# Reordering the first attention loop and the end of the expert stage in a two-layer transformer kernel

**Trace summary.** The page is one execution under the profiler, slowest core; times in us unless marked ns, Lnnn a source line. Parts: engine busy times, 40 slices in busy tenths (PEclk is TensorE's granted clock), DMA queues, the critical chain, the costliest instruction groups (busy, mean ns, idle before and its releaser), DMA issues.

```text
span 673.2 us, 13706 instructions
## 1 busy us (share of the span) xinstructions
PE 618.3 (92%) x5634; PEld 518.6 (77%) x5634; DVE 392.7 (58%) x735; ACT 329.3 (49%) x836; POOL 188.4 (28%) x194
## 2 busy tenths in 40 slices
PE   3688999999998899999899999999999999889997
PEld 1566877787877788888777888788888887668776
DVE  3678778777887647765483362352423517852553
ACT  2586667756674135433236554454454343365440
POOL 0564433243423123542043240121102003542000
PEclk9589999999999989999999999999999999999999
DMA  8440000000000344445100221101000002101023
GB/s 271 172 188 2 1 2 1 3 1 2 1 2 2 134 139 129 141 140 172 64 1 1 63 66 30 32 18 48 1 1 1 2 1 63 32 1 32 1 64 125
DMA packets 12606, 36.28 MB, mean 54 GB/s; under 512 B 2152, under 2 KB 3688, under 8 KB 11936
## 3 DMA queue, kind: packets, MB, share of 16 engines
q1 hardware_dynamic: 12304, 34.36, 15.8%
q10 hardware_dynamic: 240, 1.05, 0.6%
HBM read 34.29 MB, written 1.11 MB: 53 GB/s over the span
## 4 chain that ended last, share of the span: by engine, by line
PE 75%; DVE 9%; ACT 8%; issue 3%; DMA 3%; POOL 2%; SPq 0%; DVEq 0%; ACTq 0%
PE ps L1298 18%; PE ps L1299 17%; PE ps L1300 16%; PE ps L1418 9%; PE ps L1583 4%; ACT raw_s L663 2%; PE ps L1741 2%; PE ps L1375 2%; DMA xT<-in_x_T 2%; ACT hid L621 1%; PE ps L1403 1%; PE ps L1571 1%; PE ps L1389 1%; ACT work L656 1%; PE ps L1327 1%
## 5 line engine op out<-in xcount | busy, mean ns | idle before, releaser
L1165 DVE SCALAR_TENSOR_TENSOR strm_lo<-ps,col,strm_hi 128x512 fp32r<-128x512 f32 x32 | 24.0, 750 | 113.3 <-ACT strm_hi L779 112.1
L475 POOL TENSOR_TENSOR w_lo<-raw_w,w_hi 128x1024 fp32r<-128x1024 f32 x20 | 49.4, 2486 | 133.5 <-ACT w_hi L589 110.7
L1298 PE MATMUL ps<-w_hi,act_hi 128*128 128x512 f32 x160 | 65.8, 411 | 5.9 <-ACT junk L582 3.2
L763 ACT ACTIVATE work<-ps,col 128x512 f32<-128x512 f32 x64 | 44.2, 690 | 49.1 <-PE ps L1300 48.9
L1418 PE MATMUL ps<-raw_w,raw_s 128*128 128x256 f32 x256 | 61.1, 383 | 4.5 <-ACT raw_s L663 4.5
L1298 PE MATMUL ps<-act_hi,w_hi 128*128 128x512 f32 x160 | 63.0, 394 | 2.2 <-POOL act_lo L537 1.6
L1299 PE MATMUL ps<-w_lo,act_hi 128*128 128x512 f32 x160 | 63.9, 399 | 0.0
L1300 PE MATMUL ps<-w_hi,act_lo 128*128 128x512 f32 x160 | 63.8, 399 | 0.0
L1300 PE MATMUL ps<-act_hi,w_lo 128*128 128x512 f32 x160 | 62.3, 390 | 0.0
L1299 PE MATMUL ps<-act_lo,w_hi 128*128 128x512 f32 x160 | 62.3, 389 | 0.0
L1418 PEld LDWEIGHTS ps<-raw_w,raw_s 128*128 128x128 f32 x256 | 46.3, 190 | 12.8 <-ACT raw_s L663 7.7
(11 more groups left out here) (187 smaller groups left out, 1467.5 us busy)
## 6 DMA issues: line engine op xcount, KB each, us to landing
raw_w<-in_w_attn SPq DMA_DIRECT2D x16, 512.0 KB, 4.6
raw_s<-in_w_moe SPq DMA_DIRECT2D x11, 384.0 KB, 4.4
work<-comb_dram SPq DMA_DIRECT2D x10, 256.0 KB, 3.9
work<-comb_dram SPq DMA_DIRECT2D x18, 128.0 KB, 2.9
raw_w<-in_w_qkv SPq DMA_DIRECT2D x4, 512.0 KB, 12.7
raw_w<-in_w_o SPq DMA_DIRECT2D x1, 2048.0 KB, 7.6
raw_s<-in_w_ffn SPq DMA_DIRECT2D x8, 256.0 KB, 2.7
bd<-in_w_ada SPq DMA_DIRECT2D x1, 1536.0 KB, 6.3
```

The lines of the kernel that those rows point to most:

```text
L475: G.tensor_tensor(flat(w_lo[:, slot]), raw, flat(f32(w_hi[:, slot])), ALU.subtract).then_inc(s_piece_lo, 1)
L763: A(dst[:, h * BANK:(h + 1) * BANK], src, ACT.Identity, bias=c_(b, 4 * j + h)).then_inc(s_q1_copied, 1)
L1165: V.scalar_tensor_tensor(flat(strm_lo[:, n % SS]), ps[:, 4 + n % 2, :], c_("bv", 4 * (u // CHUNKS) + h), flat(f32(strm_hi[:, n % SS])), AL ...
L1298: mm(dst, ah, bh, start=start and i == 0, stop=False, **flags)
```

**Old kernel.**

| what | before |
|---|---|
| time, median of 3 | 677.07 us |
| profiled execution: time, span | 674.97 us, 673.2 us |
| TensorE matmul busy | 618.3 us (92%) |
| VectorE busy | 392.7 us (58%) |
| ScalarE busy | 329.3 us (49%) |
| GpSimd busy | 188.4 us (28%) |
| granted TensorE clock, mean | 0.977 |
| chain that ended last, by engine | PE 75%, DVE 9%, ACT 8%, issue 3%, DMA 3% |
| first attention, steady part of the loop | 62 to 207 us |
| expert stage | 234 to 337 us |

**Computes.**

```python
x = x + L0_ffn(conv1d(x, cond_2048) + b)   # first layer
x = x + L1_ffn(L1_cond(x))                 # second layer

# L0_ffn
h = rmsnorm(hidden); q, k, v = h @ qkv_w.T  # 16 query heads, 4 key/value heads of 128
q, k = rope(rmsnorm(q)), rope(rmsnorm(k))
hidden = hidden + softmax(causal(q @ k.T * scale)) @ v @ o_w.T
tok = rmsnorm(hidden); combine = top2(softmax(tok @ gate_w.T))
hidden + sum_e combine[:, e] * ((silu(tok @ wg[e]) * (tok @ wu[e])) @ wd[e])

# L1_cond, its first half
x1 = layernorm(x) * (1 + scale1) + shift1
q, k, v = x1 @ qkv_w + qkv_b
x = x + gate1 * (softmax(q @ k.T * scale) @ v @ out_w + out_b)
```

**Change tried.** Attention loop: the causal mask is added by a matmul of the identity with the mask into the scores' bank, not by VectorE; the two middle instructions of the rotation become one with a reversed axis; the last two projection pieces, not one, stand between the attention product and its copies' use by the output projection; the turn of the last key piece and of the next tile's input move ahead of the last heads; the exponential is issued ahead of the squares of the first piece.

Expert stage: the last three slices run first for the first token half and then for the second. The residual of the input is added in GpSimd; the layer norm is applied by ScalarE. Turns of the first four normalised tiles stand between the last products. The fillers go from 14, 14, 6, 14 and 16 to 12, 5, 14 and 14 and stand among the value projections, which come first for the first tiles.

```diff
-        MOE = [(m, c) for m in range(MI - 2) for c in range(CHUNKS)] + [
-            (MI - 2, 0), (MI - 1, 0), (MI - 2, 1), (MI - 1, 1)]
+        MOE = [(m, c) for m in range(MI - SS) for c in range(CHUNKS)] + [
+            (m, c) for c in range(CHUNKS) for m in range(MI - SS, MI)]
+        V_FIRST = (8, 9, 10, 11, 0, 1, 2, 3, 4, 5, 6, 7)
...
+            for a in range(TILES // 2):
+                t2 = slice(2 * a, 2 * a + 2)
+                G.tensor_tensor(hid[:, t2, :], xres[:, t2, :], hid[:, t2, :], ALU.add).then_inc(s_xh_ready, 1)
...
+            def apply1(t):
+                act.wait_ge(s_lrstd, t + 1)
+                if t >= 2:
+                    act.wait_ge(s_zT, t - 1)
+                A(z[:, t % 2, :], xres[:, t, :], ACT.Identity, scale=stat[:, 32 + t:33 + t],
+                  bias=bst[:, t, 5:6]).then_inc(s_z_ready, 1)
...
-                    V.tensor_tensor(r4[:, :, 0:HD], s4[:, :, HD:DH], rep(tables[:, i + 1, 0:HD], 4), ALU.mult)
-                    link(V.tensor_tensor(r4[:, :, HD:DH], s4[:, :, 0:HD], rep(tables[:, i + 1, HD:DH], 4), ALU.mult))
+                    link(V.tensor_tensor(r4.rearrange(halves, x=2), s4.rearrange(halves, x=2)[:, :, ::-1, :],
+                                         rep(tables[:, i + 1, :], 4).rearrange(halves, x=2), ALU.mult))
...
-                link(V.tensor_tensor(sm_s[:], sm_s[:], rep(k_("causal"), HQ), ALU.add))
...
             def scores0(t):
-                pe.wait_ge(s_qkT_copied, QK * (t + 1))
...
+                mm(ps[:, 4, :].rearrange("p (h k) -> p h k", h=HQ), ident_r[:], rep(causal_r[:], HQ),
+                   start=True, stop=False, **flags)
+                pe.wait_ge(s_qkT_copied, QK * (t + 1))
...
+            TURNS = ((0,), (1, 2), (3,), ())
...
                     if t + 1 < TILES and h % REP == REP - 1:
-                        turn_qk(t + 1, (h // REP,))
+                        turn_qk(t + 1, TURNS[h // REP])
+                        if h // REP == 2 and t + 2 < TILES:
+                            turn_y(t + 2)
+                    if t + 1 < TILES and h == HQ - 3:
+                        turn_qk(t + 1, (QK - 1,))
...
-                    proj(s, range(NPROJ - 1 if s >= 1 else NPROJ))
+                    proj(s, range(NPROJ - 2 if s >= 1 else NPROJ))
...
-                        proj(s, (NPROJ - 1,))
+                        proj(s, (NPROJ - 2, NPROJ - 1))
...
+            moe_up(LAST0 - 2)
+            moe_down(LAST0 - 4)
+            moe_down(LAST0 - 3)
+            moe_up(LAST0 - 1)
+            moe_down(LAST0 - 2)
+            moe_up(LAST0)
+            moe_down(LAST0 - 1)
+            moe_up(LAST0 + 1)
+            moe_down(LAST0)
...
+            moe_up(NM - 2)
+            moe_up(NM - 1)
+            turn_z(0)
+            turn_z(1)
+            moe_down(NM - 3)
+            moe_down(NM - 2)
+            turn_z(2)
+            turn_z(3)
+            moe_down(NM - 1)
...
+                    if n < CT:
+                        keep_warm((12, 5, 14, 14)[n], proj1_bank(n))
+                    pe.wait_ge(s_xn1_ready, CT * c + (k - 7 if k >= 8 else CT))
...
             def scores1(u):
-                pe.wait_ge(s_q1_copied, 12 * u + 8)
+                pe.wait_ge(s_q1_copied, 12 * u + (12 if u < CHUNKS else 8))
...
-            pe.wait_ge(s_x1_ready, 1)
-            for t in range(CT):
-                keep_warm((14, 14, 6, 14)[t], 0)
-                turn_z(t)
-            keep_warm(16, 0)
-            pe.wait_ge(s_x1_ready, 2)
```

More of the change, by code:

```diff
@@ L103, in build_program @@
         half = sb("half", [P, HQ])
+        ident_r = sb("ident_r", [P, P], F32R)
+        causal_r = sb("causal_r", [P, SEQ], F32R)
         ssq = sb("ssq", [P, 2, HKV + HQ])
@@ L164, in build_program @@
         zx = work[:, 16 * BANK:16 * BANK + 6 * D]
-        z = zx[:, 0:2 * D].rearrange("p (r n) -> p r n", r=2)
+        z = zx[:, 4 * D:6 * D].rearrange("p (r n) -> p r n", r=2)
         mt = zx[:, 2 * D:4 * D].rearrange("p (r n) -> p r n", r=2)
@@ L274, in build_program @@
         s_zT = sem("zT")
+        s_x1T = sem("x1T")
+        s_xh_ready = sem("xh_ready")
         s_xT1_copied = sem("xT1_copied")
@@ L292, in build_program @@
         s_dve_chain = sem("dve_chain")
+        s_mask_ready = sem("mask_ready")
         s_conv_mm = sem("conv_mm")
@@ L336, in build_program, with order1, proj1_bank, z_bank @@
         HD = DH // 2
-        MOE = [(m, c) for m in range(MI - 2) for c in range(CHUNKS)] + [
-            (MI - 2, 0), (MI - 1, 0), (MI - 2, 1), (MI - 1, 1)]
-        Z_BEHIND = (4, 6, 8, 10)
+        MOE = [(m, c) for m in range(MI - SS) for c in range(CHUNKS)] + [
+            (m, c) for c in range(CHUNKS) for m in range(MI - SS, MI)]
+        LAST0 = NM - SS - 1
+        V_FIRST = (8, 9, 10, 11, 0, 1, 2, 3, 4, 5, 6, 7)
+        Z_BEHIND = (5, 6, 7, 8)
+        def order1(u):
+            return V_FIRST if u < CHUNKS else range(12)
+        def proj1_bank(n):
+            return 4 + n % 2 if n < CT else n % 2
+        def z_bank(t):
+            return t % 2 if t < CT else 4 + t % 2
         FFN = ([(m, c) for c in range(CHUNKS) for m in range(SS)]
@@ L364, in raw0 @@
             return raw_p[:, i, :] if i < RAWS else raw_x[:, i - RAWS, :]
-        def y_bank(t):
-            return 3 if t == 0 else 7
+        Y_BANK = 3
         def piece_free(i):
@@ L418, in _ @@
                 if m >= SS:
+                    sp.wait_ge(s_slice_lo, m - SS + 1)
+                    sp.dma_start(raw_t[:, m % SS, :], w_moe[m]).then_inc(ld_slice[m % SS], 16)
                     sp.wait_ge(s_hm_ready, CHUNKS * (m - SS + 1))
                 spread(cb[:, m % SS, :], 0, m, INTER, ld_cb[m % SS])
-                if m >= SS:
-                    sp.wait_ge(s_slice_lo, m - SS + 1)
-                    sp.dma_start(raw_t[:, m % SS, :], w_moe[m]).then_inc(ld_slice[m % SS], 16)
                 if m in (6, 7):
@@ L528, in _ @@
                 moe_slice_lo(f)
+            pool.wait_ge(ld_xtok, 16)
+            pool.wait_ge(s_hn_ready, TILES)
+            for a in range(TILES // 2):
+                t2 = slice(2 * a, 2 * a + 2)
+                G.tensor_tensor(hid[:, t2, :], xres[:, t2, :], hid[:, t2, :], ALU.add).then_inc(s_xh_ready, 1)
             for f in range(SS, MI):
@@ L540, in _ @@
             for c in range(CHUNKS):
[L541 to L546, removed]
+                for t in range(c * CT, (c + 1) * CT):
+                    pool.wait_ge(s_lnst, t + 1)
+                    r = stat[:, 32 + t:33 + t]
+                    link(G.tensor_scalar(r, bst[:, t, 7:8], 1.0, 1e-6, ALU.mult, ALU.add))
+                    link(G.tensor_tensor(r, r, half[:, 0:1], ALU.pow))
+                    G.tensor_scalar(bst[:, t, 5:6], bst[:, t, 6:7], r, -1.0, ALU.mult, ALU.mult).then_inc(s_lrstd, 1)
+                for t in range(c * CT, (c + 1) * CT):
+                    mod_lo(t, t, mt[:, t % 2, :], s_xn1_ready)
             for i in range(RAWS, NP1):
@@ L626, in take_y, with square_y, exp0 @@
                 for m in range(DK):
-                    A(act_hi[:, m, t * P:(t + 1) * P], ps[:, y_bank(t), m * P:(m + 1) * P], ACT.Copy,
+                    A(act_hi[:, m, t * P:(t + 1) * P], ps[:, Y_BANK, m * P:(m + 1) * P], ACT.Copy,
                       scale=c_("anw", m)).then_inc(s_yhi, 1)
+            def square_y(t):
                 square(hid[:, t, :], D, stat[:, t:t + 1])
+            def exp0(t):
+                act.wait_ge(s_s0_shifted, t + 1)
+                A(sm_e[:], sm_s[:], ACT.Exp).then_inc(s_e0, 1)
             def take_proj(t, k):
@@ L645, in take_proj @@
                 A(raw[:, k, :], src, ACT.Copy).then_inc(s_raw_ready, 1)
+                if k == 0 and t >= 1:
+                    exp0(t - 1)
                 at = 4 * k
@@ L656, in take_qkT @@
                     A(qkT[:, k * BANK:(k + 1) * BANK], ps[:, QK_BANK[k], :], ACT.Copy).then_inc(s_qkT_copied, 1)
+                    if k == 3 and t + 1 < TILES:
+                        take_y(t + 1)
+                if t + 1 < TILES:
+                    square_y(t + 1)
             def take_pv0(t):
@@ L671, in _ @@
             take_y(0)
+            square_y(0)
             for i in range(3, NPROJ):
@@ L677, in _ @@
                     take_proj(s, 0)
-                if s >= 1:
-                    act.wait_ge(s_s0_shifted, s)
-                    A(sm_e[:], sm_s[:], ACT.Exp).then_inc(s_e0, 1)
+                if s == TILES:
+                    exp0(s - 1)
                 if s < TILES:
@@ L689, in _ @@
                     take_qkT(s)
-                if s < TILES - 1:
-                    take_y(s + 1)
                 if s >= TILES - 1:
@@ L719, in _ @@
                 A(cmbT[0:NE, c * BANK:(c + 1) * BANK], ps[0:NE, 2 + c, :], ACT.Copy).then_inc(s_combT_ready, 1)
-            for n in range(NM):
+            def apply1(t):
[4 more added lines that the diff above has]
+                  bias=bst[:, t, 5:6]).then_inc(s_z_ready, 1)
+            for n in range(NM - 2):
                 if n >= 2:
@@ L725, in _ @@
```

(172 more changed lines are left out.)

2 lines of the change are left out of this document (removed).

**After the run.** New time over old: 0.9923, so faster.

The changed kernel takes 671.01 us (median of 7, 670.37 to 673.53) against 677.07 for the kernel before (673.48 to 678.24). The ratio, taken over all the runs and not from the two medians (which give 0.991), is 0.9923, with a 95% interval from 0.9899 to 0.9947: faster by 0.8%. That is 5.2 us by the ratio and 6.1 by the medians, about half of the 11.5 us forecast.

The account below looks back on a forecast made before the run. TensorE was taken to bound the kernel in both places. Gains 7.0 + 1.7 + 4.2 - 0.7 = 12.2 us, less about 0.7 for new small waits, gave 11.5 us off 677.07: 665.5 us, range 660 to 672.

Parts of the forecast that it names:

- Attention loop: First attention loop: a second projection piece and the last two heads cover TensorE's two waits; 8.8 - 1.8 = 7.0 us gained.
- Expert stage: Expert stage: the 1.7 us wait for a late slice's low part goes, as two down products stand ahead of its use.
- the mask's matmul: Attention loop: one added 128x512 matmul a tile costs TensorE 0.23 us, 1.8 us for eight tiles.
- Seam: From first filler to projection: 11.5 us fall to 7.3 with 45 fillers, not 64, and the same real turns; 4.2 us gained.
- scores that lost their cover: Second attention, after the seam: its scores lose their cover behind the value pieces, costing about 0.7 us.
- the rest hides behind the last products: Seam: with 45 fillers and the same real turns 7.3 us remain, the rest hidden behind the last products; 4.2 us gained.
- The rival for the slower side: Attention loop: VectorE's softmax and rotation set the pace, TensorE waits 18 us, about 683 us; slower by over 0.5%: 0.05.

**Why the prediction was wrong by half of the gain.**

The main cause is the sum of the input's residual that was moved to GpSimd. Its four instructions ran beside the short VectorE operations that make the experts' combine weights. Four of those took 1.03 to 1.2 us each instead of 0.23, and the experts' first down product came 4.8 us later after the first up product. The prediction had this sum at nothing. The second cause is that the reordered end of the expert stage cost most of what the seam gained: from the first down product to the second attention's scores 1.1 us came off, where 5.2 were forecast. The attention loop gave 0.8 us more than forecast.

**Attention loop: the mechanism held, the size was a little too small.** The forecast was that a second projection piece and the last two heads would cover TensorE's two waits per tile, and that the mask's matmul would cost 0.23 us a tile: 7.0 us gained. The traces show 7.8 us from the first to the last attention product, a tile going from 21.73 to 20.49 us. With the loop's changes alone the kernel took 668.23 us where the kernel before took 675.62. The waits were read from the matmul rows, 4.5 and 4.3 us, and that made the sum small. A matmul's end is modelled and lies past the point at which the next can start (0.39 us long, 0.23 us apart), so the idle time behind it is understated. The weight loads' rows count more. Before, and after:

```profile
PEld ps L1418 <- ACT raw_s L663: 7.7, 8, 1.0
...
PEld ps L1389 <- ACT work L656: 6.2, 8, 1.0
```

```profile
PEld ps L1464 <- ACT work L685: 3.2, 8, 0.8
```

The first wait shrinks to 0.5 us after. So by these rows about 10.2 us of idle time went (7.7 + 6.2 - 3.2 - 0.5); less 1.8 for the mask that is 8.4. The matmul rows give 6.3 by the same count (4.5 + 4.3 - 0.4 - 0.3 - 1.8). The measured 7.8 lies between them, nearer the weight loads.

**Expert stage: the wait went, others came.** The forecast was 1.7 us from the wait for the low part of a late slice. It went. But ScalarE and VectorE need their time between an up product and its down product, and in the last ones of the first token half TensorE now runs only one other up product in between, not two: three waits for the down product's input, 2.0 us in all, where that kind of wait was 0.7 us. With the four sums moved behind later weight slices and the up products put one place earlier in this tail, the three waits were gone and the stretch from the first down product to the end of the last took 84.6 us, not 87.4 as with the sums moved alone. The medians, 665.49 and 666.52 us, differ by less than that, and their intervals overlap.

**Seam: as forecast by its own count, but paid for in the stage ahead of it.** The forecast was 4.2 us from fewer fillers and from real turns hidden behind the last products, less 0.7 for scores that lost their cover: 3.5 net. From the end of the last down product to the scores, 29.62 us became 25.90, so 3.7; the scores wait 0.87 us for their copy. But TensorE was already the bound of the expert stage, so the eight turns of the normalised tiles did not hide there: they take 8 x 0.12 = 0.95 us of it, and waits of 0.6 and 0.7 us came with them. The step that failed is "the rest hides behind the last products". With it about 1.5 us of the 3.7 are left. The stretch from the first down product to the end of the last grew by 2.65 us. The waits and turns named here (1.7 and 0.7 us gone; 2.0, 0.95, 0.6 and 0.7 us new) add up to 1.85 by the matmul rows and to 3.45 by the weight loads' rows of the same waits; the measured 2.65 lies between them.

**The main miss: the sums in GpSimd.** The forecast's sum has no term for moving the input's sum to GpSimd, so it put it at nothing without a reason. That step failed, and it is the main reason why only half of the gain came. The four sums stand behind the third weight slice in GpSimd's order and so run just when VectorE computes the combine weights. Each VectorE operation with two operands in SBUF then lasts about as long as a sum (one every 1.24 us): 1.03 to 1.2 us for 64 columns instead of 0.23. The weights come late, TensorE waits 4.2 us for them, and the first down product comes 23.7 us after the first up product, not 18.9. Of these 4.8 us, 3.4 pass before the turns of the weights, and 1.4 behind them, where TensorE runs slow: the rows of the granted clock after are

```profile
231.00:237.00 6.00, 2.04 (x10) 1.34 (x8) 5.72 (x9) 0.60 (x1) 5.62 (x6) 0.89 0.00 0
237.00:243.00 6.00, 5.73 (x19) 4.26 (x20) 1.41 (x3) 1.06 (x2) 0.00 (x0) 0.54 0.04 5
```

(stretch, length, busy time of TensorE's matmuls and weight loads, VectorE, ScalarE and GpSimd, then the clock.) The 0.54 is mostly the 1.2 GHz level. TensorE had stood idle for 4.2 us before, and from 239.36 to 242.35 us its matmuls are 0.43 us apart, where they are 0.23 apart at 2.4 GHz. With the same four sums placed behind the next four slices the kernel took 666.52 us; with no sum in GpSimd 666.61, beside 670.87 for the changed kernel; and with the sums alone added to the kernel before it was slower, 680.48 us against 675.62. The Trainium skill, in "SBUF — State Buffer" under "Who interferes with whom", says that a VectorE instruction with two SBUF inputs contends with a GpSimd instruction that reads SBUF. The trace agrees: the reciprocal at 231.77, with one input, took its usual 0.21 us beside the first of the sums, and the two-input operations behind it took 1.03 to 1.2.

**The rival for the slower side fell.** It was that softmax and rotation on VectorE would set the loop's pace and cost 18 us. The tile time fell to 20.49 us, and of the loop's two waits the matmul rows show only single ones of 0.3 and 0.4 us.

What stays open: the time up to the first attention product was 0.7 us shorter after, but the changed kernel itself has 63.2 us in one trace and 64.3 in another, and it is 63.9 us in the kernel before, 65.1 with the loop alone and 66.1 with the sums alone, so this is spread between runs and not credited to the change. No run took the reordered tail or the seam alone on the kernel before; what they gained and cost is read from stretches of the traces. And the 4.3 us between the changed kernel and the one without the sums rests on medians whose ratios' intervals overlap; the stretch up to the first down product, 23.7 and 23.2 us in two traces with the sums there and 18.5 without, is the stronger evidence.

**What to carry to other kernels.**

Work that is moved to GpSimd is not free because GpSimd is idle: look at what VectorE does at that very moment, and keep GpSimd's two-operand sums away from short operations that TensorE waits for. When TensorE bounds a stage, turns and products put into it cost their full time, and a down product moved closer to its up product needs the whole chain of ScalarE and VectorE between them to be counted again. Read waits that you mean to remove from the weight loads' rows as well as the matmuls'.

**What the runs showed of the hardware.**

In these traces a VectorE operation with two inputs in SBUF waits for the end of the GpSimd instruction that runs beside it. An operation on 64 columns grew from 0.23 to 1.19 us beside sums that came every 1.24 us; it did not slow in proportion to its own size. The kernel before had one such case already, an addition on 8 columns that took 1.19 us beside a subtraction of 1.28 us on GpSimd:

```profile
238.12 1.28 POOL L482 TENSOR_TENSOR strm_lo<-raw_s,strm_hi 128x512 fp32r<-128x512 f32 x1
238.24 1.19 DVE L1068 TENSOR_TENSOR bst<-rt 128x8 f32<-128x8 f32 x1
```

An operation with one of its inputs in PSUM was not held up. With the sums moved behind the slices, both kinds stand beside one long GpSimd subtraction:

```profile
256.69 2.85 POOL L489 TENSOR_TENSOR w_lo<-raw_w,w_hi 128x1024 fp32r<-128x1024 f32 x1
...
257.21 0.68 DVE L1154 TENSOR_TENSOR work<-work,ps 128x512 f32<-128x512 f32 x1
...
257.92 2.17 DVE L1141 TENSOR_TENSOR work<-work 128x512 f32<-128x512 f32 x1
```

The first VectorE operation has one input in PSUM and takes 0.68 us, as it does at 247.26 us with GpSimd idle. The second has both in SBUF; it takes 0.69 us at 247.97, and 2.17 here, where it ends 0.55 us after the subtraction. GpSimd waits in turn: its subtraction on 256 columns, 0.74 us otherwise, took 1.19 at 254.29 us, where a VectorE operation with both inputs in SBUF ran until 254.88.
